# Two gates written out turn by turn, and two expert routings by one flat scan, in a two-layer graph-and-mixture kernel

## The chip, the cores and the metric

The kernel runs on one core of a Trainium2 chip. The metric is the device time of one execution in microseconds (us). The core has five engines that run their own instruction streams: TensorE (PE), VectorE (DVE), ScalarE (ACT), GpSimd (POOL) and SyncE (SP). They meet only at semaphores and at whole-core barriers.

## The reference

The input is `x` with 3125 nodes of 256 features and 50000 edges. The reference makes four steps, each adding to `x`:

```
xn = layernorm(x)
x = x + gnn0(xn, edges) + mix0(xn)          # quaternion GNN, linear attention
x = x + ffn0(layernorm(x))                  # 8 experts, top 1, capacity 489 rows each
xn = layernorm(x)
x = x + gnn1(xn, edges) + mix1(xn)          # edge attention GNN, linear attention
x = x + ffn1(layernorm(x))                  # 16 experts, top 2
```

The change touches what comes before each set of experts. The gate is `logits = layernorm(x) @ gate_w + gate_b`, with 8 columns in layer 0 and 16 in layer 1. The routing finds each node's expert and its rank among the nodes with that expert, in node order. In layer 0, ranks from 489 on are dropped:

```
idx = argmax(softmax(logits));  one_hot = one_hot(idx)
pos = (cumsum(one_hot, axis=0) * one_hot).sum(-1) - 1;  kept = pos < C
```

In layer 1 no row is dropped, and each expert's rows fill whole groups of 256.

## The kernel before

Nodes lie as 125 partitions (R) by 25 columns (NT); a turn is 5 columns (U5), so a pass over the nodes has 5 turns. Only stages that matter here are named, in order of time.

The **edge aggregation of layer 0** ends, and DVE raises the semaphore `placed`. From there POOL writes 12-byte edge records for layer 1 into DRAM. `p_columns` (L867 to L875) issues one indirect DMA for each of 391 columns of 128 edges. This work has no hurry of its own until layer 1's edge stage, and it is dealt out by hand:

```
GATED, EXPERT, TURN1 = 151, 13, 22
BACK, LATER = GATED + EXPERT * NG0, EC - TURN1 * (NT // U5)
```

GATED columns come after `placed`, beside the batch norm and layer 0's gate and routing. EXPERT columns go ahead of each of 8 experts (13 x 8 = 104). BACK to LATER (255 to 281, 26 columns) are issued while the experts' output is added to `x` (the back stage). Then 22 go with each of 5 turns of layer 1's first stage (110).

Barriers (`barrier`, L228 to L240) separate the stages. POOL takes part in all but three of them. It takes part in those behind layer 0's routing, its experts and its back stage, where every engine waits for POOL's last column and drain.

**The gate** (`t_gate`, `a_gate`, `v_gate`, `s_gate`, L1094 to L1135) is a hardware loop over 5 turns. In a turn DVE computes statistics, ACT the square root, and DVE writes five normalised tiles into `xs` in the scratch memory SCR. PE transposes them (L285, by way of two PSUM halves that ACT copies out at L294) and multiplies by the gate weights (L1104). DVE adds the gate bias (L1124) and begins the next turn. `xs` is one buffer: DVE fills it again only when PE has turned it, when SP's DMA to `hrow` has read it, and in layer 1 also when POOL's copy to `XN` (L1143) has. `XN` is kept for the end of the kernel.

**The choice** (`v_choose`) takes the best one or two experts of each node on DVE.

**The routing** (`v_route`, L1204) goes over experts two at a time. `v_count` counts each expert's nodes on a partition, two small matmuls add the counts over partitions, `v_totals` makes start positions, and `v_place` runs a scan for each expert and copies ranks into `pos` by predicate. Then for each of 25 (layer 0) or 50 (layer 1) columns DVE builds two one-hots (L900 for the tile of 128 rows, L901 for the row in it, times the node number), and PE adds their product into one PSUM bank (L906), so that each expert's slot holds its node number. Four buffers of each one-hot stand between DVE and PE. Matmuls of zeros (L912) open and close the bank. `toX` and `idxX`, the addresses of the experts' indirect DMAs, come from the bank.

**The experts** (`p_expert` L1307, `t_expert`, `a_expert`, `v_expert`) follow. For each expert of layer 0, POOL issues its share of columns, 4 gathers of rows for an expert two ahead (L1315), and 4 scatters of result rows (L1324), each behind DVE's evacuation (L1420).

Of the kernel before, what the change touches and what calls it, by code (L numbers as in the profile page):

```python
# [5 lines left out]
ALU = mybir.AluOpType  # L6
# [11 lines left out]
NT = 25  # L18
# [68 lines left out]
def gps_kernel(nc, A, out):  # L87
    ctx = ExitStack()
    with ctx:
# [190 lines left out]
        def t_turn(t, b, i, u):  # L280

            t.wait_ge(S("x_xs"), (b + i) * U5 + (u + 1))
            t.wait_ge(S("x_xT"), freed(b + i, u, 2))
            for h in range(2):
                k = t.transpose(half(u)[:, h, 0:R], xs[:, u, h * 128:(h + 1) * 128], ident[0:R, 0:R])  # L285
            k.then_inc(S("x_turned"), 1)
# [348 lines left out]
        inb = c(2, 2 * NT, dt=I32)  # L635
        run = c(2, EC)
        pos = c(EC)
        bsum = c(2 * NT)
# [15 lines left out]
        SORT = {"r0": 1, "r1": 2}  # L654
        MOVED = {"r0": 0, "r1": K0 * NT}
# [96 lines left out]

        def v_count(v, P, C, *blocks_):

            for n, b in enumerate(blocks_):
                v.tensor_scalar(inb[0:P, n, 0:C], blkF[0:P, 0:C], iota[0:P, ds(b, 1)], 0.0, ALU.is_equal, ALU.add,
                                accum_out=cnt[0:P, ds(b, 1)])
            v.drain()

        def t_count(t, ph, K):  # L760

            P = R
            t.wait_ge(S("s_cnt"), SORT[ph])
            t.matmul(psum[0][:, 0:K], ones[0:P, :], cnt[0:P, 0:K], start=True, stop=True)
            t.matmul(psum[1][0:P, 0:K], tri[0:P, 0:P], cnt[0:P, 0:K], start=True, stop=True
                     ).then_inc(S("s_tot"), 1)

        def v_totals(v, ph, K, gt, fixed=False):

            shift = (128 * gt).bit_length() - 1  # L770
            v.drain().then_inc(S("s_cnt"), 1)
            v.wait_ge(S("s_tot"), SORT[ph])
            v.tensor_scalar(ngI[:, 0:K], psum[0][:, 0:K], float(128 * gt - 1), None, ALU.add)
            v.drain()
            v.tensor_scalar(ngI[:, 0:K], ngI[:, 0:K], shift, None, ALU.logical_shift_right)
            v.drain()
            v.tensor_copy(ngF[:, 0:K], ngI[:, 0:K])
            v.drain()
            v.tensor_tensor_scan(cum[:, 0:K], ones[:, 0:K], ngF[:, 0:K], 0.0, ALU.mult, ALU.add)
            v.drain()  # L780
            v.tensor_tensor(base[:, 0:K], cum[:, 0:K], ngF[:, 0:K], ALU.subtract)
            v.drain()

            v.tensor_scalar(base[:, 0:K], iota[:, 0:K] if fixed else base[:, 0:K], float(128 * gt), None, ALU.mult)
            v.drain()
            P = R
            v.scalar_tensor_tensor(offs[0:P, 0:K], psum[1][0:P, 0:K], -1.0, base[0:P, 0:K], ALU.add, ALU.add)
            v.drain()

        def v_place(v, P, C, G, *blocks_, bases=False, after=0, more=False):  # L790

            def passed(b):

                v.scalar_tensor_tensor(gbF[:, 0:G], iota[:, 0:G], cum[:, ds(b, 1)], gbF[:, 0:G], ALU.is_ge, ALU.add)

            at = slice(after, C)
            for n, b in enumerate(blocks_):
                v.tensor_scalar(inb[0:P, n, at], blkF[0:P, at], iota[0:P, ds(b, 1)], None, ALU.is_equal)
            if not after:
                passed(blocks_[0])  # L800
            v.drain()
            for n, b in enumerate(blocks_):
                v.tensor_tensor_scan(run[0:P, n, at], one_row[0:P, at], inb[0:P, n, at], offs[0:P, ds(b, 1)],
                                     ALU.mult, ALU.add)
            if more:
                v.drain()
                for n, b in enumerate(blocks_):
                    v.tensor_copy(offs[0:P, ds(b, 1)], run[0:P, n, C - 1:C])
            if bases:
                v.scalar_tensor_tensor(bsum[0:P, at], inb[0:P, 0, at], base[0:P, ds(blocks_[0], 1)], bsum[0:P, at],  # L810
                                       ALU.mult, ALU.add)
            v.drain()
            v.copy_predicated(pos[0:P, at], inb[0:P, 0, at], run[0:P, 0, at])
            for n, b in list(enumerate(blocks_))[1:]:
                if not after:
                    passed(b)
                v.drain()
                v.copy_predicated(pos[0:P, at], inb[0:P, n, at], run[0:P, n, at])
            if bases:
                for n, b in list(enumerate(blocks_))[1:]:  # L820
                    v.scalar_tensor_tensor(bsum[0:P, at], inb[0:P, n, at], base[0:P, ds(b, 1)], bsum[0:P, at],
                                           ALU.mult, ALU.add)
            v.drain()

        def v_group_blocks(v, K, G, gblk):

            v.tensor_scalar(gbF[:, 0:G], gbF[:, 0:G], float(K - 1), None, ALU.min)
            v.drain()
            v.tensor_copy(gblk[:, 0:G], gbF[:, 0:G])

# [66 lines left out]
        def v_onehot(v, ph, i, u, T, per):
            col = i * per + u
            v.wait_ge(S("s_used"), freed(i, u, OB, per) + MOVED[ph])
            v.tensor_scalar(ot[:, u % OB, 0:T], iota[0:R, 0:T], tF[:, ds(col, 1)], None, ALU.is_equal)  # L900
            v.tensor_scalar(oq[:, u % OB, :], iota[0:R, 0:128], qF[:, ds(col, 1)], packed[:, ds(col, 1)],  # L901
                            ALU.is_equal, ALU.mult).then_inc(S("s_onehot"), 1)

        def t_move(t, ph, i, u, T, per):
            t.wait_ge(S("s_onehot"), i * per + (u + 1 + MOVED[ph]))
            t.matmul(psum[6][:, 0:T], oq[:, u % OB, :], ot[:, u % OB, 0:T], start=False, stop=False,  # L906
                     skip_group_check=True).then_inc(S("s_used"), 1)
# [185 lines left out]

        def t_gate(t, ph, gw, NX):  # L1094
            if ph == "g0":
                seed(t, "g_lgp")
            with t.Fori(0, NT // U5) as i:
                for u in range(U5):
                    t_turn(t, BEFORE[ph], i, u)
                t.wait_ge(S("g_lg"), GATE[ph] + i + 1)  # L1100
                for u in range(U5):
                    t.wait_ge(S("x_xT"), done(BEFORE[ph] + i, u))
                    for h in range(2):
                        k = t.matmul(psum[2][0:R, u * NX:(u + 1) * NX], xT[:, u, h, :], gw[:, h, :],  # L1104
                                     start=(h == 0), stop=(h == 1))
                    k.then_inc(S("g_lgp"), 1)

        def a_gate(a, ph):
            with a.Fori(0, NT // U5) as i:
                a_sqrt(a, BEFORE[ph], i)  # L1110
                for u in range(U5):
                    a_turned(a, BEFORE[ph], i, u, lambda: a.wait_ge(S("g_lgp"), freed(GATE[ph] + i, u, U5)))

        def v_gate(v, ph, gb, NX, keep):
            if ph == "g0":
                seed(v, "g_lg", n=1)
            with v.Fori(0, NT // U5) as i:
# [1192 lines left out]
```

## Time and profile before

| what | value |
|---|---|
| median of 3 runs | 3227.16 us (3220.72 to 3227.48) |
| the profiled execution's own time | 3222.44 us |
| its span, first to last instruction | 3220.5 us |
| PE busy | 2080.8 us (65%) |
| POOL busy | 1969.5 us (61%) |
| DVE busy | 1417.4 us (44%) |
| ACT busy | 932.2 us (29%) |
| granted TensorE clock, mean | 0.78 of full speed |

The numbers come from one profiled execution, and positions are us from its first instruction. No engine is busy throughout: the kernel is a row of stages with different limits, so a busy share says little, and each stage has to be read for what ends it. Register, semaphore and DMA-issuing instructions are not counted as busy, apart from POOL's indirect DMAs, whose descriptors POOL makes itself. A granted clock of 0.50 is 1.2 GHz on TensorE, 1.00 is 2.4 GHz.

### The profile page before, as it was taken

The numbers are of one execution on the slowest core, as the hardware profiler recorded it, in microseconds if no ns is written. First come the engines' busy times: TensorE is split into PE (matmuls) and PEld (weight loads), VectorE is DVE, ScalarE is ACT, GpSimd is POOL, SyncE is SP. The second block draws the span as 40 slices with busy tenths as digits, with TensorE's granted clock in tenths as the row PEclk, the third lists the DMA queues.
The fourth block names the chain that finished last, engine by engine and source line by source line (L and its number), as shares of the span: only waits on it lengthen the run. The fifth ranks groups of instructions, "written<-read, shape, count | busy, mean of one in ns | idle before, by whom it ended". The sixth has DMA issues, their size and how long they took to land.

```text
span 3220.5 us, 32171 instructions
## 1 busy us (share of the span) xinstructions
PE 2080.8 (65%) x7931; PEld 1593.6 (49%) x7931; DVE 1417.4 (44%) x3242; ACT 932.2 (29%) x2397; POOL 1969.5 (61%) x1949
## 2 busy tenths in 40 slices
PE   0679940466667654179927867777777653799970
PEld 0347730345555533157724445555555432688860
DVE  7546630467544434210044435555555675210007
ACT  0324310222232203012204435555555311122220
POOL 3777777777777767756665667776677410244430
PEclk6789975687777765589968877878878775799995
DMA  5110000433444321033210023333334300366642
GB/s 143 25 25 2 2 2 1 137 118 114 122 125 130 117 20 46 1 115 118 89 47 17 17 57 101 94 94 93 93 94 90 30 16 24 124 194 192 203 146 109
DMA packets 140227, 264.60 MB, mean 82 GB/s; under 512 B 56678, under 2 KB 73933, under 8 KB 138959
## 3 DMA queue, kind: packets, MB, share of 16 engines
q0 software_dynamic: 76864, 143.33, 17.4%
q1 hardware_dynamic: 61944, 113.56, 11.1%
q10 hardware_dynamic: 1300, 6.40, 0.5%
q8 instruction: 41, 0.67, 0.1%
q14 instruction: 78, 0.64, 0.1%
HBM read 226.73 MB, written 36.42 MB: 82 GB/s over the span
## 4 chain that ended last, share of the span: by engine, by line
PE 44%; POOL 20%; DVE 11%; issue 10%; DMA 7%; DVEq 3%; ACT 2%; SPq 2%; POOLq 1%; ACTq 0%
POOL slot L874 17%; PE bank L1362 8%; PE bank L1877 8%; PE bank L1372 8%; PE bank L964 5%; DMA SCR<-tab,slots 5%; PE bank L1865 3%; PE bank L1855 3%; POOL SCR L932 2%; PE bank L1573 1%; PE bank L1578 1%; SPq L1996 1%; DVE SCR L1745 1%; DVE WD L1768 1%; POOLq L234 1%
## 5 line engine op out<-in xcount | busy, mean ns | idle before, releaser
L874 POOL DMA_INDIRECT slot<-rec,place x782 | 816.8, 1044 | 303.4 <-issue 237.7
L1722 POOL DMA_INDIRECT SCR<-tab,slots x440 | 438.3, 996 | 192.8 <-issue 126.7
L932 POOL DMA_INDIRECT SCR<-tab,slots x416 | 434.7, 1045 | 133.8 <-issue 97.5
L964 PE MATMUL bank<-SCR 128*125 128x256 f32 x832 | 293.2, 513 | 324.7 <-DMA SCR<-tab,slots 290.9
L964 PEld LDWEIGHTS bank<-SCR 128*125 128x125 f32 x832 | 198.7, 251 | 390.7 <-issue 271.9
L1420 DVE TENSOR_TENSOR xnT<-bank,xnT 128x256 f32<-128x256 f32 x112 | 47.6, 425 | 561.0 <-PE bank L1372 561.0
L1362 PE MATMUL bank<-xnT,SCR 128*128 128x256 f32 (+1 forms) x896 | 276.9, 464 | 21.6 <-ACT xnT L1394 13.5
L980 DVE TENSOR_TENSOR AGG<-AGG,bank 125x256 f32 x416 | 175.4, 422 | 260.9 <-PE bank L964 230.1
L1877 PE MATMUL bank<-SCR,WD 128*125 128x258 f32 x880 | 285.2, 491 | 0.1
L1372 PE MATMUL bank<-SCR 128*128 128x256 f32 x1152 | 261.0, 383 | 18.5 <-ACT SCR L1401 18.5
L1362 PEld LDWEIGHTS bank<-xnT,SCR 128*128 128x128 f32 x896 | 233.5, 322 | 59.2 <-issue 30.8
L1324 POOL DMA_INDIRECT yt<-xnT,toX x112 | 111.1, 992 | 232.9 <-DVE xnT L1420 202.5
L1372 PEld LDWEIGHTS bank<-SCR 128*128 128x128 f32 x1152 | 214.9, 190 | 59.2 <-ACT SCR L1401 23.2
L1877 PEld LDWEIGHTS bank<-SCR,WD 128*125 128x125 f32 x880 | 211.7, 252 | 62.8 <-ACT WD L1836 10.0
L1401 ACT ACTIVATE SCR<-bank,SCR 128x256 f32<-128x256 f32 (+1 forms) x224 | 120.0, 536 | 309.8 <-PE bank L1362 309.8
L1865 PE MATMUL bank<-ident,WD 125*128 125x125 f32 x440 | 99.8, 394 | 155.8 <-DVE WD L1768 155.8
L1777 DVE SCALAR_TENSOR_TENSOR AGG<-AGG,SCR,bank 125x258 f32 x220 | 106.3, 483 | 209.8 <-PE bank L1877 209.4
L1811 ACT ACTIVATE SCR<-SCR 128x125 f32<-128x125 bf16 x440 | 133.6, 387 | 216.8 <-DVE SCR L1738 216.8
L952 ACT ACTIVATE SCR<-SCR,slots 128x125 f32<-128x125 bf16 x416 | 126.3, 386 | 241.8 <-DVE SCR L940 239.7
L1315 POOL DMA_INDIRECT xnT<-hrow,idxX x112 | 109.1, 974 | 126.0 <-DVEq L236 82.5
L1865 PEld LDWEIGHTS bank<-ident,WD 125*128 125x128 f32 x440 | 74.9, 203 | 170.4 <-DVE WD L1768 170.4
L285 PE MATMUL bank<-ident,SCR 125*128 125x125 f32 x200 | 57.6, 429 | 119.4 <-DVE SCR L269 110.7
(314 smaller groups left out, 3413.9 us busy)
## 6 DMA issues: line engine op xcount, KB each, us to landing
SCR<-in_L_ffn_w SPq DMA_DIRECT2D x80, 512.0 KB
SCR<-in_L_ffn_w SPq DMA_DIRECT2D x16, 1024.0 KB
SCR<-tab,slots POOLq DMA_INDIRECT x856, 2.8
slot<-rec,place POOLq DMA_INDIRECT x782
XN<-in_edge_attr SPq DMA_DIRECT2D x48, 256.0 KB
hrow<-SCR SPq DMA_DIRECT2D x10, 625.0 KB
SCR<-yt ACTq DMA_DIRECT2D x10, 625.0 KB
xnT<-in_L_ffn_b SPq DMA_DIRECT2D x48, 128.0 KB
```

The lines of the kernel that those rows point to most:

```text
L874: p.indirect_dma_start(table, bass.IndirectOffsetOnAxis(ap=place[0:lanes, c:c + 1], axis=0), rec[0:lanes, c, :], None).then_inc(S(f"sent{q ...
L932: p.indirect_dma_start(g0[:, u, :], None, tab0, bass.IndirectOffsetOnAxis(ap=slots_[:, t, 1:2].bitcast(I32), axis=0)).then_inc(S(f"e0_in{u ...
L952: a.activation(sel[:, t % RING0, :], cmp[:, b % 2, k * R:(k + 1) * R], ACT.Identity, scale=slots_[:, t, 2:3]).then_inc(S("e0_sel"), 1)
L964: t.matmul(psum[2 + n % 4][0:R, 0:D], sel[:, n % RING0, :], g0[:, n % RING0, :], start=True, stop=True).then_inc(S("e0_sum"), 1)
L980: v.tensor_tensor(a, a, psum[2 + n % 4][0:R, 0:D], ALU.add).then_inc(S("e0_acc"), 1)
L1362: j = t.matmul(psum[2 + f % 2][:, 0:128 * GX], w[:, h, :, f], xgT[:, u, h, 0:128 * GX], start=(h == 0), stop=(h == 1))
L1372: j = t.matmul(o, ht[:, f, k * 128:(k + 1) * 128], ew2[:, u, f * D:(f + 1) * D], start=(f == 0), stop=(f == FC - 1))
L1401: a.activation(ht[:, f, 0:128 * GX], psum[2 + f % 2][:, 0:128 * GX], ACT.Relu, bias=eb1[:, u, f:f + 1]).then_inc(S("m_h"), 1)
L1722: p.indirect_dma_start(g1[:, t % (RING1 * TB), :], None, tab1, bass.IndirectOffsetOnAxis(ap=slots_[:, t, 1:2].bitcast(I32), axis=0)).then_ ...
L1811: a.activation(xe[:, q, k, :], far[:, q, k * R:(k + 1) * R], ACT.Identity, bias=gs[:, q, k:k + 1], scale=-BIG).then_inc(S("e1_x"), 1)
L1865: m = t.transpose(psum[4 + j % 2][:, k * 128:k * 128 + R], E1[:, j % 2, k * 128:(k + 1) * 128], ident[0:R, 0:R])
L1877: m = t.matmul(psum[6 + g % 2][0:R, 0:ROW1], Ps[:, j % 2, w * GT1 + k, :], g1[:, (g * GT1 + k) % (RING1 * TB), :], start=(k == 0), stop=(k ...
```

## The change

The gate is written out instead of looped. `v_norm_kept` writes each normalised tile straight into `XN`, PE and SP read it there, and the copy on POOL (`p_keep`) goes. DVE adds turn i - 1's bias behind turn i's normalisation, and the logits alternate between two PSUM banks. PE transposes a turn, multiplies it, and goes on to the next.

The routing compares all experts at once: a flat array of experts x columns (200 elements a partition in layer 0, 800 in layer 1), one scan over it that restarts at each expert, the same two small matmuls, one add, one multiply and one sum over experts. One-hots are built for ten columns at a time with two buffers, and the node number is multiplied into the tile one-hot, the narrow one. The zero matmuls go.

The 391 columns on POOL are dealt out anew: 92 beside batch norm, gate and routing, 17 with each expert (136), then 53 (228 to 281) in the back stage, and 22 a turn as before.

The core of the diff:

```
+        def v_norm_kept(v, b, i):
+            for u in range(U5):
+                v.bn_stats(st6[:, u, :], X[:, i * U5 + u, :])
+            v.drain()
+            for u in range(U5):
+                k = v.bn_aggr(mv[:, u, :], st6[:, u, :])
+            k.then_inc(S("x_var"), 1)
+            v.wait_ge(S("x_sd"), b + i + 1)
+            v.reciprocal(rs[:, :], sd[:, :])
+            v.drain()
+            for u in range(U5):
+                v.tensor_scalar(XN[:, i * U5 + u, :], X[:, i * U5 + u, :], mv[:, u, 0:1],
+                                rs[:, u:u + 1], ALU.subtract, ALU.mult).then_inc(S("x_xs"), 1)
...
 t_gate
-            with t.Fori(0, NT // U5) as i:
-                for u in range(U5):
-                    t_turn(t, BEFORE[ph], i, u)
-                t.wait_ge(S("g_lg"), GATE[ph] + i + 1)
+            for i in range(NT // U5):
+                for u in range(U5):
+                    t_turn(t, BEFORE[ph], i, u, XN[:, i * U5 + u, :])
+                logits(i)
...
 v_gate
+            for i in range(NT // U5):
+                v_norm_kept(v, BEFORE[ph], i)
+                if i >= 1:
+                    logits(i - 1)
+            logits(NT // U5 - 1)
...
 s_gate
-                s.dma_start(tiles(hrow)[:, ds(i * U5, U5), :], xs[:, :, :]).then_inc(S("g_hout"), 16)
+                s.dma_start(tiles(hrow)[:, i * U5:(i + 1) * U5, :], XN[:, i * U5:(i + 1) * U5, :]
+                            ).then_inc(S("g_hout"), 16)
-        def p_keep(p, ph):
...
+        def v_ranks_in_expert(v, ph, K, NX):
+            C = NT * K
+            v.memset(keep, 1.0)
+            v.drain()
+            v.memset(keep[:, :, 0:1], 0.0)
+            v.tensor_tensor(here, choice[:, 0:C].unsqueeze(1).broadcast_to([R, NX, C]),
+                            iota[0:R, 0:NX].unsqueeze(2).broadcast_to([R, NX, C]), ALU.is_equal)
+            v.drain()
+            v.tensor_tensor_scan(upto_e[:, 0:NX * C], keep_e[:, 0:NX * C], at_e[:, 0:NX * C], 0.0, ALU.mult, ALU.add)
+            v.drain().then_inc(S("s_cnt"), 1)
...
 v_route
+            v.tensor_tensor(upto_, upto_, adj[:, 0:NX].unsqueeze(2).broadcast_to([R, NX, C]), ALU.add)
+            v.drain()
+            v.tensor_tensor(upto_, upto_, here, ALU.mult)
+            v.drain()
+            v.tensor_reduce(rank[:, 0:C], upto_.rearrange("p e j -> p j e"), AX_X, ALU.add)
...
+        def v_onehots_of(v, ph, n, first, end, M):
+            w, q = end - first, n % 2
+            if n >= 2:
+                v.wait_ge(S("s_used"), BATCHES[ph] + n - 1)
+            v.tensor_tensor(tiles_, iota[0:R, 0:M].unsqueeze(1).broadcast_to([R, w, M]),
+                            tF[:, first:end].unsqueeze(2).broadcast_to([R, w, M]), ALU.is_equal)
+            v.tensor_tensor(rows_, iota[0:R, 0:128].unsqueeze(1).broadcast_to([R, w, 128]),
+                            qF[:, first:end].unsqueeze(2).broadcast_to([R, w, 128]), ALU.is_equal)
+            v.drain()
+            v.tensor_tensor(tiles_, tiles_, token[:, first:end].unsqueeze(2).broadcast_to([R, w, M]), ALU.mult
+                            ).then_inc(S("s_onehot"), 1)
...
-            t_bounds(t, M, True, (6,))
-            with t.Fori(0, NT * K // U5) as i:
-                for u in range(U5):
-                    t_move(t, ph, i, u, M, U5)
-            t_bounds(t, M, False, (6,)).then_inc(S("s_moved"), 1)
+            for n, (first, end) in enumerate(over(K)):
+                t.wait_ge(S("s_onehot"), BATCHES[ph] + n + 1)
+                for k in range(end - first):
+                    j = t.matmul(psum[6][:, 0:M], oq[:, n % 2, k * 128:(k + 1) * 128], ot[:, n % 2, k * M:(k + 1) * M],
+                                 start=(first + k == 0), stop=(first + k == NT * K - 1))
+                j.then_inc(S("s_used"), 1)
...
-        GATED, EXPERT, TURN1 = 151, 13, 22
+        GATED, EXPERT, TURN1 = 92, 17, 22
```

M is 32 in layer 0 and 80 in layer 1, and OB is 10. In layer 1, `v_bases_of_groups` makes the start positions in six small instructions, and `v_groups_experts` fills the table of group numbers in four more, behind the last one-hots.

## Rows read from the trace of the kernel before

**Rows 1.** Windows by stage: us, busy of each engine (x count), PEclk, DMA share, GB/s.

```profile
1323.00:1372.70 49.70, 0.00 (x0) 0.00 (x0) 0.03 (x1) 0.00 (x0) 34.87 (x36) 0.50 0.02 1
1392.90:1645.00 252.10, 233.71 (x824) 182.65 (x824) 13.59 (x32) 52.65 (x92) 148.93 (x154) 0.97 0.27 89
...
1645.00:1700.50 55.50, 0.00 (x0) 0.00 (x0) 45.41 (x55) 0.00 (x0) 36.37 (x26) 0.50 0.17 59
...
2629.00:2686.30 57.30, 34.42 (x150) 29.30 (x150) 21.56 (x85) 18.41 (x36) 6.27 (x5) 0.50 0.15 56
```

**Rows 2.** The chain that ended last, end of layer 0's routing: start, us, what.

```profile
1353.49 19.15 POOLq L234
1372.67 0.69 DVE xnT L1521
```

**Rows 3.** POOL's timeline, first, one stalled, and last of 151 columns.

```profile
1152.24 1.01 POOL L874 DMA_INDIRECT slot<-rec,place  x1 [12.24 <-DVEq L2168]
...
1166.28 7.11 POOL L874 DMA_INDIRECT slot<-rec,place  x1 [0.30 <-issue]
...
1367.77 0.97 POOL L874 DMA_INDIRECT slot<-rec,place  x1 [0.30 <-issue]
```

**Rows 4.** DVE's timeline: in batch norm, and the last instruction of layer 0's routing.

```profile
1165.73 6.82 DVE L1004 TENSOR_TENSOR AGG<-AGG,SCR 125x6400 f32<-125x6400 f32 x1
...
1322.54 0.34 DVE L1241 TENSOR_SCALAR idxX<-SCR 128x32 int32<-128x32 f32 x1
```

**Rows 5.** POOL in layer 0's experts: columns in total, then two scatters in the timeline.

```profile
L874 POOL DMA_INDIRECT slot<-rec,place x104 | 100.8, 969 | 33.0 <-issue 33.0
...
1426.46 0.97 POOL L1324 DMA_INDIRECT yt<-xnT,toX  x1 [2.48 <-DVE xnT L1420]
...
1635.80 0.96 POOL L1324 DMA_INDIRECT yt<-xnT,toX  x1 [2.49 <-DVE xnT L1420]
```

**Rows 6.** Back stage: POOL's columns 1, 10 and 26, and DVE behind the barrier.

```profile
1646.21 0.96 POOL L874 DMA_INDIRECT slot<-rec,place  x1 [9.45 <-PEq L236]
...
1658.38 2.03 POOL L874 DMA_INDIRECT slot<-rec,place  x1 [0.31 <-issue]
...
1688.87 1.34 POOL L874 DMA_INDIRECT slot<-rec,place  x1 [0.30 <-issue]
...
1700.60 0.06 DVE L1633 MEMSET SCR<- 125x5 f32 x1 [0.40 <-DVEq L236]
```

**Rows 7.** Layer 1's gate: PE's first turn; DVE's start, and its choice behind turn five.

```profile
2632.99 3.11 PE L285 MATMUL bank<-ident,SCR 125*128 125x125 f32 x10 [18.17 <-DVE SCR L269]
2635.90 4.22 PE L1104 MATMUL bank<-gw,SCR 128*125 128x16 f32 x20
...
2629.26 1.73 DVE L258 BATCH_NORM_STATS2 st<-X 125x6 f32 x5 [0.61 <-DVEq L236]
...
2686.79 0.57 DVE L1164 TENSOR_REDUCE SCR<-LG 125x25 f32<-125x400 f32 x1 [0.61 <-DMA hrow<-SCR]
```

**Rows 8.** Layer 1's routing in the timelines of DVE, PE and POOL.

```profile
2695.44 1.30 DVE L681 MEMSET SCR<- 128x391 f32 x4 [0.19 <-issue]
...
2729.59 0.26 DVE L900 TENSOR_SCALAR SCR<-iota,SCR 125x80 f32<-125x80 f32 x1 [0.36 <-issue]
...
2761.50 0.20 DVE L1233 TENSOR_SCALAR SCR<-spare 128x80 f32<-128x80 f32 x1 [1.24 <-PE bank L912]
...
2730.18 2.43 PE L906 MATMUL bank<-SCR 125*128 125x80 f32 x10 [23.31 <-DVE SCR L901]
...
2763.86 0.97 POOL L1315 DMA_INDIRECT xnT<-hrow,idxX  x1 [82.53 <-DVEq L236]
```

**Rows 9.** DVE by form in layer 1's routing: 400-element compare, 50-element scan.

```profile
L803 DVE TENSOR_TENSOR_SCAN SCR<-SCR 125x50 f32<-125x50 f32 x16 | 4.3, 309 | 1.3 <-issue 1.3
...
L1166 DVE TENSOR_TENSOR SCR<-LG,SCR 125x400 f32<-125x400 f32 x2 | 1.2, 576 | 0.1
```

**Rows 10.** Windows in layer 1's first expert, columns as in rows 1.

```profile
2777.00:2778.00 1.00, 1.00 (x5) 0.92 (x4) 0.00 (x0) 0.19 (x1) 0.00 (x0) 0.82 0.11 25
```

More of the change, by code:

```diff
@@ L284, in t_turn @@
             for h in range(2):
-                k = t.transpose(half(u)[:, h, 0:R], xs[:, u, h * 128:(h + 1) * 128], ident[0:R, 0:R])
+                at = slice(h * 128, (h + 1) * 128)
+                k = t.transpose(half(u)[:, h, 0:R], xs[:, u, at] if rows is None else rows[:, at], ident[0:R, 0:R])
             k.then_inc(S("x_turned"), 1)
@@ L768, in v_totals @@
[L768 to L823, printed above, removed]
@@ L1202, in a_choose @@
             a.activation(z, z, ACT.Exp).then_inc(S("g_ex"), 1)
+        choice = c(2 * NT, rows=R)
+        token = c(2 * NT, rows=R)
+        at_e = c(2 * NT * X1, rows=R)
+        upto_e = c(2 * NT * X1, rows=R)
+        keep_e = c(2 * NT * X1, rows=R)
+        adj = c(X1, rows=R)
+        rank = c(2 * NT, rows=R)
+        rankI = c(2 * NT, rows=R, dt=I32)
+        tileI = c(2 * NT, rows=R, dt=I32)
+        tF = c(2 * NT, rows=R)
+        qF = c(2 * NT, rows=R)
+        xgroupsI, xgroups, xcum, xbase = c(X1, dt=I32), c(X1), c(X1), c(X1)
@@ new lines, in gps_kernel, with by_expert, over @@
+        passed = c(NG1, X1)
+        gbX = c(NG1)
+        OB = 10
+        MT = max(M0, M1)
+        ot = c(2, OB * MT, rows=R)
+        oq = c(2, OB * 128, rows=R)
+        fromF = c(M1)
+        emptyF = c(M1)
+        def by_expert(t, K, NX):
+            return t[:, 0:NX * NT * K].rearrange("p (e j) -> p e j", e=NX)
+        def over(K):
+            return [(n, min(n + OB, NT * K)) for n in range(0, NT * K, OB)]
+        ROUTE = {"r0": 1, "r1": 2}
+        BATCHES = {"r0": 0, "r1": len(over(K0))}
@@ L1207, in v_route @@
             GX = GX0 if K == 1 else GX1
[L1208 to L1217 removed]
+            v_ranks_in_expert(v, ph, K, NX)
@@ new lines, in v_route @@
+            v.drain()
+            v.tensor_scalar(tileI[:, 0:C], rankI[:, 0:C], 7, None, ALU.logical_shift_right)
+            v.tensor_scalar(rankI[:, 0:C], rankI[:, 0:C], 127, None, ALU.bitwise_and)
+            v.drain()
+            v.tensor_copy(tF[:, 0:C], tileI[:, 0:C])
+            v.tensor_copy(qF[:, 0:C], rankI[:, 0:C])
+            v.drain()
+            for n, (first, end) in enumerate(over(K)):
+                v_onehots_of(v, ph, n, first, end, M)
+            if K > 1:
+                v_groups_experts(v, NX, NG1)
```

172 lines of the change are left out of this document (71 added, 101 removed).

## The prediction

> **What bounds the kernel now.** I read the page first, then the chain that ended last, then one table of windows cut at the barriers, then the engines' timelines in the stages that the change touches. The page shows no engine that is busy throughout, so each stage is asked what ends it.
>
> Layer 0's gate and routing end on POOL, not on the work that the change rewrites. DVE is through with the routing at 1322.9 [rows 4]. In the window from 1323 to 1372.7, PE and ACT do nothing and POOL issues columns [rows 1]. The chain goes through POOL's drain to DVE's first instruction behind the barrier at 1372.67 [rows 2]. POOL's 151 columns run from 1152.24 to 1368.74 [rows 3], and the barrier opens 3.9 us behind the last of them. A free column costs 0.97 us and 0.30 us of issue, 1.27 together. Four of the 151 took about 7 us each, and the reader is to see that the one at 1166.28 [rows 3] lies under a 6.82 us two-input instruction of DVE that began at 1165.73 [rows 4].
>
> Layer 0's experts end on PE: 233.7 of 252.1 us busy at clock 0.97 [rows 1]. The back stage ends on DVE: 26 columns are out at 1690.2, and DVE's next stage starts at 1700.60 [rows 6].
>
> Layer 1's gate and routing lie wholly on the path. POOL has nothing to issue and waits 82.5 us for the barrier, and the stage runs from 2629.26 to 2763.86, 134.6 us [rows 7, 8]. The gate's engines take turns: in 57.3 us PE is busy 34.4, DVE 21.6 and ACT 18.4 [rows 1].
>
> **Layer 0, gate and routing.** POOL gives up 59 columns: 59 x 1.27 = 74.9 us, so the last ends at 1368.7 - 74.9 = 1293.8. The batch norm's stalls stay. New are stalls under the one-hots, which are two-input instructions of 320 and 1280 elements. For their price I go to the back stage, where DVE runs such instructions back to back: columns 10 to 26 come 1.906 us apart (1688.87 - 1658.38 over 16), 0.63 us above the free price, 3.2 us lost in each 9.5 us of DVE work [rows 6]. DVE's one-hots of layer 0 are two and a half batches of about 2.5 us (0.49 + 1.49 + 0.49), 6.2 us in all. A third of that is 2.1 us; I take 2.4. The bounds are nothing and the whole 6.2. Release: 1293.8 + 2.4 + 3.9 = 1300.1 in place of 1372.67, -72.5 us.
>
> Is DVE through by then? PE's first transpose of a turn to its last gate product takes 7.13 us (2632.99 to 2640.12) [rows 7], the same in both layers. With the new order PE has no reason to pause between turns. DVE's own turn (statistics at 2629.26 to first tile at 2632.4, four more tiles, a bias) is about 5.3 us, so PE sets the pace. From 1221.7 that gives 3.7 + 5 x 7.13 + 0.5 = 39.9 us for the gate, then 3.9 for the choice, about 6.0 for the flat ranks, 2.5 for the first one-hots, 25 columns x 0.486 = 12.2 of products (one column is two of the ten matmuls in 2.43 us [rows 8]), 1.3 for the addresses: DVE is done near 1287.5. POOL's release covers it by 12.6 us. So the rewriting of layer 0 earns nothing of its own; it is what lets the smaller column share pay. If the cover were gone, each us of DVE would count.
>
> The Trainium skill, page "SBUF — State Buffer", section "Who interferes with whom", says that a DVE instruction with two SBUF inputs holds off a GpSimd instruction that reads SBUF for as long as it lasts. The trace agrees in the 7.11 us column under the 6.82 us instruction [rows 3, 4]. Taken in full the rule makes the 2.4 us above 6.2, and the sum 3.8 us higher.
>
> **Layer 0, experts.** POOL now issues 17 columns, 4 gathers and 4 scatters for an expert: 25 x 1.27 = 31.8 us, against 21 x 1.27 = 26.7 before. PE's expert takes about 30.1 us. Not every expert pays the difference, because POOL is ahead at the start and needs no gathers for the last two. I follow it through in the old trace's positions. The first scatters wait for DVE as before, last one at 1426.46 [rows 5], free again at 1427.7. Then each expert adds 21.6 (columns), 5.1 (gathers), 5.1 (scatters): expert 1 ends at 1459.5, 2 at 1491.3, 3 at 1523.1, 4 at 1554.9, 5 at 1586.7; experts 6 and 7 have no gathers, 1613.4 and 1640.1. The last result tile is ready at 1635.0, so POOL ends 3.3 us later than it did (1635.80 + 0.96 = 1636.8) [rows 5]: +3.3 us. On the way expert 5's scatter is about 12 us late (1586.7 against tiles ready at 1574.8). What waits for it is DVE's reuse of the four output buffers for expert 6, first at 1595.9, and PE behind DVE. The scatter that frees the first of them issues near 1581.6, so PE does not notice.
>
> **Back stage.** 53 columns instead of 26. The 26th starts at 1688.87. Until DVE is done at 1700.2, 5.9 more follow at 1.906 us. The other 21.1 come free, 26.8 us, and the last is over at 1728.0; with 3.9 for the release, 1731.9 in place of 1700.60 [rows 6]. That is +31.3 us: the barrier here waits for POOL, whose 10 us of slack are used up, and everything queued behind it (layer 1's first normalisation) is late by as much. If the barrier went by DVE alone, it would be nothing; without the crowding by DVE, +25.
>
> **Layer 1, gate.** Old: 2629.26 to the choice at 2686.79, 57.5 us [rows 7]. New, by PE's pace: 3.7 + 35.7 + 0.5 = 39.9. Gain 17.6. Bounds: nothing if the turns do not overlap, 57.5 - 30.8 = 26.7 if DVE's 5.3 us set the pace from the second turn on. The waits that take over are ACT's copies, which PE's transposes already wait for inside the 7.13.
>
> **Layer 1, routing.** Old, first memset to first one-hot: 2695.44 to 2729.59, 34.15 us [rows 8]. New: 800-element instructions on DVE. A 400-element one takes 0.576 [rows 9], about 0.16 fixed and 1.04 ns an element, so 0.99; with its drain 1.06. Memset 0.85, compare 1.15, scan. The scan is not in the trace at this length; 50 elements take 0.309 [rows 9], and at 2.1 ns an element (two of 50 in 0.54) it is 1.84 + 0.07; the bounds are 1.0 and 2.9. Then 1.4 for PE's two small products, 6 x 0.25 for the bases, 3 x 1.06 for add, multiply and sum, 0.9 for tile and row: 10.9 us. Gain 23.2.
>
> One-hots and products: old 2729.59 to 2761.50 plus 2.36 to the gather at 2763.86 [rows 8]. New: the first batch takes DVE 0.99 + 1.49 + 0.07 + 0.99 = 3.5; then PE, five batches of 20 matmuls at 0.243 = 24.3 at the clock of now. DVE builds the next batch in that time. End 27.9, plus 2.07. Gain 4.3. The choice is unchanged, 8.65. POOL's copies (6.3 us) were beside other work: nothing.
>
> **Sum.** -72.5 + 3.3 + 31.3 - 17.6 - 23.2 - 4.3 = -83.0. The profiled execution took 3222.4 for a span of 3220.5, so 3139.4. Of the runs, two were about 5 us above it and one 1.7 below, so I add 1.6 and say 3141.
>
> **Rivals.** *PE gets the fast clock.* In both rewritten stages PE stands at 0.50 now [rows 1]; in layer 1's experts it rose to 1.00 at 2777, about 6 us after its work became dense [rows 10]. The new products are dense for 24 us. At 2.4 GHz DVE's batches of 3.5 us set the pace, 5 x 3.5 + 2.5 = 20.0 in place of 27.8, and the gate could drop to its bound, 9 us less: together -17, 3124. Against it: the gate's 7.1 us bursts never raised the clock in ten turns. The Trainium skill, "TensorE: Matmul & The Clock Gate", Part 1, says that the low clock is the default and sustained activity releases it. By it the products, at least, would be fast, 8 us less: 3133.
>
> *POOL sets the experts' pace.* If the late scatters reach PE, seven experts cost 31.8 instead of 30.1 and POOL still ends late: +12 in place of +3.3, and with both one-sided bounds (scan 1.0, stalls 3.8) 3155.
>
> *The gate does not overlap.* If a wait I have not seen keeps the turns apart, layer 1 keeps its 17.6: 3159.
>
> *Slower.* POOL's lateness in the experts opens gaps in PE's work, and the clock falls to 1.2 GHz there. The stage has 233.7 us of matmul at 0.97 [rows 1]; all of it at half the clock would cost 230. It decides from 83 / 230, when over a third of the stage runs slow. 12 us of lateness against 30 us of buffer speak against it.
>
> **Chances.** Forecast (3132 to 3148) 0.55; fast clock (3118 to 3132) 0.22; POOL's pace (3148 to 3157) 0.10; no overlap 0.07; slower 0.03; left over 0.03. Range 3118 to 3158. Within 0.2% is about what a measurement of this kernel can tell from no change. Faster 0.95, same 0.01, slower 0.04.
>
> **What would show it.** Right: 92 columns ending near 1296 and the barrier near 1300, PE's gate turns 7.1 us apart with no idle time for DVE, the back stage about 86 us long with POOL's drain ahead of its end, layer 1's gate and routing near 90 us. Wrong: idle time of PE in the experts put down to DVE's evacuation, DVE done with layer 0's routing behind POOL, or a granted clock of 1.00 in layer 1's routing.

## The result and the profile after

The changed kernel takes 3138.78 us (median of 4, 3137.22 to 3141.18), the kernel before 3227.28 beside it (4 runs, 3220.72 to 3227.48). The ratio is 0.9733, interval 0.9717 to 0.9748. The forecast was 3141 us. The profiled execution took 3139.55 us for a span of 3137.5, so 83.0 us of span are gone.

The windows by stage answer to [rows 1]: us, busy of PE, PE's weight loads, DVE, ACT and POOL (x count of instructions), granted clock, DMA share, GB/s. In order: behind POOL's last column of layer 0, layer 0's experts, back stage while DVE works, back stage behind DVE, layer 1's gate, layer 1's products.

```profile
1297.30:1305.80 8.50, 0.00 (x0) 0.00 (x0) 0.00 (x0) 0.00 (x0) 0.00 (x0) 0.50 0.00 0
1325.60:1567.00 241.40, 233.44 (x823) 182.53 (x824) 13.16 (x31) 52.62 (x92) 175.53 (x181) 0.99 0.28 91
1581.40:1635.30 53.90, 0.00 (x0) 0.00 (x0) 45.52 (x55) 0.00 (x0) 44.43 (x32) 0.50 0.18 60
1635.30:1667.50 32.20, 0.00 (x0) 0.00 (x0) 0.00 (x0) 0.00 (x0) 21.15 (x22) 0.50 0.02 1
2593.80:2633.90 40.10, 33.37 (x150) 29.07 (x150) 21.18 (x85) 12.86 (x32) 0.00 (x0) 0.50 0.21 81
2657.40:2679.00 21.60, 21.60 (x100) 21.40 (x100) 15.42 (x17) 0.00 (x0) 0.00 (x0) 0.50 0.00 1
```

The 49.7 us in which PE, ACT and DVE waited for POOL in layer 0 [rows 1] have shrunk, but not to nothing. In the first row nothing at all is busy for 8.5 us: POOL has issued its last column and the barrier is still shut. DVE itself was done at 1287.3, so its whole wait is 18.5 us. In the fourth, 32.2 us long, DVE is done and POOL alone works. The last two rows are the rewritten stages of layer 1.

The chain that ended last, at the end of layer 0's routing (start, us, what), answers to [rows 2]:

```profile
1281.95 23.83 POOLq L234
1305.80 0.69 DVE xnT L1528
```

POOL's timeline answers to [rows 3, 6, 8]: the first column of the gate stage, the two that were held up under the new one-hots, the last of the 92, the first gather of layer 0, the back stage's first and last column, the first gather of layer 1.

```profile
1153.86 1.01 POOL L806 DMA_INDIRECT slot<-rec,place  x1 [13.01 <-DVEq L2174]
...
1273.91 1.83 POOL L806 DMA_INDIRECT slot<-rec,place  x1 [0.30 <-issue]
1276.04 2.07 POOL L806 DMA_INDIRECT slot<-rec,place  x1 [0.30 <-issue]
...
1296.24 0.97 POOL L806 DMA_INDIRECT slot<-rec,place  x1 [0.30 <-issue]
1306.83 0.97 POOL L1322 DMA_INDIRECT xnT<-hrow,idxX  x1 [9.62 <-PEq L1350]
...
1581.42 0.97 POOL L806 DMA_INDIRECT slot<-rec,place  x1 [8.15 <-PEq L236]
...
1661.89 0.97 POOL L806 DMA_INDIRECT slot<-rec,place  x1 [0.30 <-issue]
...
2681.10 0.97 POOL L1322 DMA_INDIRECT xnT<-hrow,idxX  x1 [113.14 <-DVEq L236]
```

DVE's timeline answers to [rows 4, 6, 7, 8]: end of layer 0's routing, start of layer 1's first stage, start of its gate, its choice, its first memset, its first one-hot, its last address.

```profile
1287.15 0.18 DVE L1247 TENSOR_SCALAR idxX<-SCR 128x32 int32<-128x32 f32 x1
...
1667.56 0.06 DVE L1640 MEMSET SCR<- 125x5 f32 x1 [32.31 <-POOLq L234]
...
2593.83 1.73 DVE L283 BATCH_NORM_STATS2 st<-X 125x6 f32<-125x256 f32 x5 [0.41 <-POOLq L234]
...
2633.92 0.57 DVE L1069 TENSOR_REDUCE SCR<-LG 125x25 f32<-125x400 f32 x1
...
2642.65 0.72 DVE L1150 MEMSET SCR<- 125x800 f32 x1 [0.27 <-issue]
...
2653.88 0.99 DVE L1192 TENSOR_TENSOR SCR<-iota,SCR 125x800 f32<-125x800 f32 x1
...
2679.98 0.20 DVE L1247 TENSOR_SCALAR idxX<-SCR 128x80 int32<-128x80 f32 x1
```

PE's timeline in layer 1, two turns of the gate and the products, answers to [rows 7, 8]:

```profile
2598.78 3.05 PE L301 MATMUL bank<-ident,XN 125*128 125x125 f32 x10 [17.57 <-DVE XN L292]
2601.62 4.22 PE L1014 MATMUL bank<-gw,SCR 128*125 128x16 f32 x20
2605.68 3.06 PE L301 MATMUL bank<-ident,XN 125*128 125x125 f32 x10
...
2657.39 21.62 PE L1255 MATMUL bank<-SCR 125*128 125x80 f32 x100 [9.90 <-DVE SCR L1197]
```

PE's turns start 6.90 us apart, and PE names no wait between them. The products are one unbroken run of 100 matmul records. The trace shows each product as two records, so the 50 products (one for each of 50 columns of nodes) are 100 records of 0.216 us. In layer 0 the 25 products are 50 records and take 10.87 us, the same price for a product 32 wide as here for one 80 wide.

Cut at these instructions, the two spans compare as follows. Before rounding, the last column sums to the 83.0 us.

| stretch | before | after | difference |
|---|---|---|---|
| start to layer 0's gate | 1221.74 | 1222.94 | +1.2 |
| layer 0 gate and routing, to DVE behind the barrier | 150.93 | 82.86 | -68.1 |
| layer 0 experts, to POOL's first back-stage column | 273.54 | 275.62 | +2.1 |
| back stage | 54.39 | 86.14 | +31.8 |
| layer 1, first stage to gate | 928.66 | 926.27 | -2.4 |
| gate | 57.53 | 40.09 | -17.4 |
| choice | 8.65 | 8.73 | +0.1 |
| ranks, to the first one-hot | 34.15 | 11.23 | -22.9 |
| one-hots, products, to the first gather | 34.27 | 27.22 | -7.1 |
| rest | 456.64 | 456.40 | -0.2 |

### The profile page after: what moved, and what is told of

The parts are those of the page before. It is cut to its first block, busy times and chain, and to the rows that moved or that the text cites. A ratio compares the mean times of both kernels' runs of the same rounds, so it can differ in the third digit from the quotient of the medians.

```text
span 3137.5 us, 30896 instructions
## 1 busy us (share of the span) xinstructions
PE 2063.1 (66%) x7923; PEld 1582.5 (50%) x7923; DVE 1382.8 (44%) x2961; ACT 920.2 (29%) x2389; POOL 1970.1 (63%) x1944
## 3 DMA queue, kind: packets, MB, share of 16 engines
q1 hardware_dynamic: 61944, 113.56, 11.3%
## 4 chain that ended last, share of the span: by engine, by line
PE 45%; POOL 21%; issue 10%; DVE 10%; DMA 7%; DVEq 2%; ACT 2%; POOLq 2%; SPq 2%; ACTq 0%; PEldq 0%
POOL slot L806 18%; PE bank L1884 9%; PE bank L1369 9%; PE bank L1379 8%; DMA SCR<-tab,slots 5%; PE bank L873 5%; PE bank L1872 3%; PE bank L1862 3%; POOL SCR L841 3%; POOLq L234 2%; PE bank L1580 1%; PE bank L1585 1%; SPq L2003 1%; DVE SCR L1752 1%; DVE WD L1775 1%
## 5 line engine op out<-in xcount | busy, mean ns | idle before, releaser
L1369 PE MATMUL bank<-xnT,SCR 128*128 128x256 f32 (+1 forms) x896 | 276.6, 464 | 21.6 <-ACT xnT L1401 13.5
L1379 PE MATMUL bank<-SCR 128*128 128x256 f32 x1152 | 261.0, 383 | 18.5 <-ACT SCR L1408 18.5
L1379 PEld LDWEIGHTS bank<-SCR 128*128 128x128 f32 x1152 | 214.9, 190 | 59.2 <-ACT SCR L1408 23.2
L849 DVE TENSOR_TENSOR SCR<-iota,slots 128x1000 bf16<-128x1000 f32 x52 | 62.2, 1197 | 127.2 <-POOLq L234 126.0
```

Source lines behind the costliest of these rows:

```text
L1369: j = t.matmul(psum[2 + f % 2][:, 0:128 * GX], w[:, h, :, f], xgT[:, u, h, 0:128 * GX], start=(h == 0), stop=(h == 1))
L1379: j = t.matmul(o, ht[:, f, k * 128:(k + 1) * 128], ew2[:, u, f * D:(f + 1) * D], start=(f == 0), stop=(f == FC - 1))
```

## The experiments

Three questions: does each part of the change earn what the sum gave it, why does layer 0's barrier open 8.6 us behind POOL's last column and not 3.9, and why does the clock stay at 0.50 under unbroken products. Times are medians; each ratio is to runs of the kernel before on the same chip.

**The new code with the old split** (`e1_old_split`).

```diff
-        GATED, EXPERT, TURN1 = 92, 17, 22
+        GATED, EXPERT, TURN1 = 151, 13, 22
```

> The changed kernel with the old shares of columns: 151 ahead of layer 0's routing barrier, 13 in each expert, 22 in each of layer 1's first turns. If the smaller share alone opens layer 0's barrier earlier, POOL is again the last one there: its last column 59 x 1.27 = 74.9 us later than the changed kernel's 1297.2, and the barrier near 1376 to 1380. The experts give back 2.1 and the back stage 31.7 us: 3139.6 + 74.9 - 33.8 = 3181, or 3176 if the release takes 3.9 us as in the kernel before instead of the 8.6 of the changed one. Rival, the rewritten gate and routing of layer 0 shorten it by themselves: barrier near 1306, time near 3139.6 - 33.8 = 3106.

Measured: 3173.98 us, ratio to before 0.9847 (0.9830 to 0.9864). POOL's last column and first gather, then DVE behind the barrier:

```profile
1373.83 0.97 POOL L806 DMA_INDIRECT slot<-rec,place  x1 [0.31 <-issue]
1379.77 0.97 POOL L1322 DMA_INDIRECT xnT<-hrow,idxX  x1 [4.96 <-PEq L1350]
...
1378.74 0.69 DVE L1528 TENSOR_TENSOR xnT<-WD,attb 128x512 f32<-128x512 f32 x1 [89.05 <-POOLq L234]
```

DVE now waits 89 us for POOL. The rewritten code of layer 0 earns nothing by itself, as the prediction had it. Of the 49 us that are left, 47.4 are the gate and routing of layer 1 (134.60 to 87.25). The release is 3.94 us again (1374.80 to 1378.74).

**The old code with the new split** (`e2_old_code_new_split`), the same line of the diff the other way round, in the kernel before.

> The kernel before with the new shares 92, 17, 22 and nothing else. POOL's last column ends near 1296, DVE is done with the old routing near 1323, so DVE opens the barrier near 1324: 48.5 us less in layer 0, 2.1 more in the experts, 31.7 more in the back stage: 3222.4 - 48.5 + 33.8 = 3207.7. If the rewriting gave nothing that the split needs, it would be 3222.4 - 66.9 + 33.8 = 3189.

Measured: 3202.75 us, 0.9943 (0.9926 to 0.9959). DVE's last address and POOL's first gather:

```profile
1325.37 0.18 DVE L1241 TENSOR_SCALAR idxX<-SCR 128x32 int32<-128x32 f32 x1
...
1326.69 0.97 POOL L1315 DMA_INDIRECT xnT<-hrow,idxX  x1 [29.82 <-PEq L1343]
```

POOL waits 29.8 us, and DVE opens the barrier. Split alone 0.6% less, code alone 1.5%, both 2.7%. The remaining 0.6%, some 18 us, is earned only together: with the old code DVE is done at 1325.6, with the new one POOL sets 1305.8. Counted from the gate's start, layer 0's gate and routing take 100.9 and 82.9 us. The time is 5 us under the forecast, about as far as the stretch from layer 1's first stage to its gate lies under the kernel before (922.9 against 928.7), which this edit does not touch.

**The new kernel with the old gate** (`e3_old_gate`). The loops of PE, ACT, DVE and SP and POOL's copy all come back. Shown are DVE's loop and the copy.

```diff
-            for i in range(NT // U5):
-                v_norm_kept(v, BEFORE[ph], i)
-                if i >= 1:
-                    logits(i - 1)
+            with v.Fori(0, NT // U5) as i:
+                v_norm(v, BEFORE[ph], i, kept)
+                v.wait_ge(S("g_lgp"), done(GATE[ph] + i, U5 - 1))
...
+            p_keep(p, "g1")
```

> The changed kernel with the old gate: the loop over five turns, one bank of logits, normalising into the turn's buffer and POOL's copy. Layer 1's gate goes back from 40.1 to about 57.5 us, +17.4. In layer 0 DVE is done 17.4 us later, at 1304.7, still not behind the barrier at 1305.8: nothing. 3139.6 + 17.4 = 3157. Rival, layer 0's end goes by DVE too: up to 3174. Rival, the barrier of layer 0 moves with what POOL does 8.6 us before it and not with DVE: same 3157, but the profile shows the barrier where it was.

Measured: 3159.51 us, 0.9807 (0.9790 to 0.9823). PE's first two turns in layer 1:

```profile
2600.79 3.11 PE L301 MATMUL bank<-ident,SCR 125*128 125x125 f32 x10 [18.27 <-DVE SCR L269]
2603.70 4.22 PE L1016 MATMUL bank<-gw,SCR 128*125 128x16 f32 x20
2612.23 3.11 PE L301 MATMUL bank<-ident,SCR 125*128 125x125 f32 x10 [4.31 <-DVE SCR L269]
```

PE waits 4.3 us for DVE in each turn, and turns are 11.44 us apart instead of 6.90. Layer 1's gate and routing take 104.74 us (2597.07 to 2701.81) against 87.27: 17.5 us. In layer 0 DVE is done at 1305.6, and the barrier opens at 1307.49, 8.59 us behind POOL's last column. The gate's gain is all layer 1's. The medians differ by 20.7 us (3159.51 and 3138.78, taken on different chips), 3 more than the stage.

**25 and 28 columns in layer 1's turns** (`e4_turn25`, `e7_turn28`).

```diff
-        GATED, EXPERT, TURN1 = 92, 17, 22
+        GATED, EXPERT, TURN1 = 92, 17, 25        # 28 in the other
```

> The changed kernel with 25 instead of 22 columns in each of layer 1's first five turns, so 38 instead of 53 in the back stage. If the back stage waits for POOL, it gets 15 x 1.27 = 19.1 us shorter. Each of the five turns gives POOL 3.8 us more against 3.3 to 6.2 us in which it waits for DVE now: 0 to 2 us later in all. 3139.6 - 19.1 + 1 = 3121.5. Rival, POOL sets the pace of those turns once they hold 25: 5 x 3.8 = 19 us given back, 3139.

> 28 columns in each of layer 1's first five turns, 23 in the back stage. The back stage then ends by DVE at 1635.6 as with 26 columns in the kernel before: 31.7 us less than in the changed kernel. With 25 in a turn (e4_turn25) the turns kept their length. 28 are 7.6 us more than 22, against 3.3 to 6.2 us of waiting: if that wait is all the room there is, 1.4 to 4.3 us a turn are given back, 14 in all: 3138.8 - 31.7 + 14 = 3121. Rival, what POOL does behind the columns is not needed at once: 3107.

Measured: 3115.37 us with 25 (0.9672, 0.9655 to 0.9688) and 3114.79 with 28 (0.9669, 0.9652 to 0.9686). With 25, POOL's last column of the back stage and DVE behind the barrier:

```profile
1640.89 0.97 POOL L806 DMA_INDIRECT slot<-rec,place  x1 [0.30 <-issue]
...
1645.34 0.06 DVE L1640 MEMSET SCR<- 125x5 f32 x1 [11.97 <-POOLq L234]
```

DVE waits 12.0 instead of 32.3 us. The back stage is 20.4 us shorter (86.14 to 65.74), for 15 x 1.27 = 19.1 of columns and 1.2 of release. The turns, from one start of DVE's statistics to the next, kept their length (35.7, 36.7, 37.0, 37.3 us against 35.9, 36.8, 37.1, 37.2). The time is 6 us under the forecast: the back stage gave 1.3 more than forecast, and the stretch to layer 1's gate took 922.6 us, the low end of where it lies without any change to it. With 28 DVE ends the back stage (0.43 us of waiting), but the turns are 36.0, 37.8, 40.0 and 38.1 us long, and from the first stage to the gate it takes 933.5 us, where the eleven kernels of up to 25 columns took 922.6 to 928.8. The back stage's further 11.3 us are given back there: POOL's 28 x 1.27 = 35.6 us and its 3.5 us of copies are more than a turn of 37. ACT now waits 20.5 us for POOL's copies behind the columns, and with 22 or 25 columns it doesn't wait for them. The time lies between the two forecasts, 3121 and 3107.

**81, 17, 29** (`e8_81_17_29`).

> 81 columns ahead of layer 0's barrier, 17 in each expert, 29 in each of layer 1's turns, 29 in the back stage. Layer 0: last column near 1283.2, DVE done at 1287.3. With the 8.6 us that the release took in each run of 92 columns POOL still opens the barrier, near 1291.8, 14 us earlier; with 3.9 us DVE opens it near 1287.8, 18 earlier. Back stage: by DVE, 31.7 us less. The turns give back 2.7 to 5.6 us each if POOL's wait is all the room, 20 in all: 3138.8 - 14 - 31.7 + 20 = 3113. Rival, there is more room: 3093.

Measured: 3105.68 us, 0.9636 (0.9620 to 0.9652). POOL's last column of the gate stage, DVE behind the barrier, and what ACT waited for in layer 1's first turns (us in total, times, longest):

```profile
1284.85 0.96 POOL L806 DMA_INDIRECT slot<-rec,place  x1 [0.30 <-issue]
...
1293.51 0.69 DVE L1528 TENSOR_TENSOR xnT<-WD,attb 128x512 f32<-128x512 f32 x1 [4.83 <-POOLq L234]
...
ACT SCR L310 <- POOL xnT L1691: 24.4, 8, 6.5
```

The release took 7.70 us, neither of the two figures. ACT's wait for POOL's copies, 20.5 us with 28 columns, is 24.4 with 29, and from the first stage to the gate it takes 938.1 us, some 12 more than in the changed kernel. The time is 7 us under the first forecast and 13 over the rival's: about 8 of the 20 us were room. Against 28 columns layer 0 gains 14.9 us (11 columns and 0.9 of release) and the turns lose 4.7, which leaves 10.2; the medians differ by 9.1.

**What the release goes by** (`e10_gated95`, `e11_padded`).

```diff
-        GATED, EXPERT, TURN1 = 92, 17, 22
+        GATED, EXPERT, TURN1 = 95, 17, 22
```
```diff
+            for _ in range(12):
+                p.sem_inc(S("holds_waits"), 1)
             p_columns(p, 1, 0, GATED, slot1)
```

> The changed kernel with 95 instead of 92 columns ahead of layer 0's barrier, 50 in the back stage. The release behind POOL's last column took 8.59 us in each of the runs of 92 columns, 7.70 with 81, 3.94 with 151. Theory one, it goes by the place of the last column in POOL's batches of eight (151 and 95 are both seven beyond a multiple of eight): 3.9 us, so the barrier opens 3.8 - 4.7 = 0.9 us earlier than with 92, and with 3 x 1.27 less in the back stage the time is 3134. Theory two, it goes by where the barrier stands in POOL's program: another number, anywhere from 3.5 to 8.6, and the time 3134 to 3139.

> The changed kernel with twelve semaphore increments, on a semaphore that nobody waits for, ahead of POOL's 92 columns, and nothing else. If the 8.59 us of the release go by the number of columns, they stay. If they go by where the barrier stands in POOL's program, they change, to anything from 3.5 to 8.6. The time is within 5 us of the changed kernel's 3138.8.

Measured: 3139.58 us with 95 (0.9745, 0.9720 to 0.9770), 3142.12 in a single execution with the increments. The last column of the gate stage on POOL and DVE behind the barrier, with 95 and then with the increments:

```profile
1300.16 0.97 POOL L806 DMA_INDIRECT slot<-rec,place  x1 [0.30 <-issue]
...
1309.96 0.69 DVE L1528 TENSOR_TENSOR xnT<-WD,attb 128x512 f32<-128x512 f32 x1 [22.51 <-POOLq L234]
```

```profile
1299.45 0.97 POOL L806 DMA_INDIRECT slot<-rec,place  x1 [0.30 <-issue]
...
1309.01 0.69 DVE L1528 TENSOR_TENSOR xnT<-WD,attb 128x512 f32<-128x512 f32 x1 [18.46 <-POOLq L234]
```

Neither theory holds. 95 columns give 8.83 us, not 3.9, and twelve more instructions ahead, the one displacement tried, leave 8.59 to the hundredth. Set out by columns, the figures lie on a line: 7.70 with 81, 8.59 with 92, 8.83 with 95, which is 0.08 us a column. The back stage gives the same slope: 3.48 with 38, 4.46 with 50, 4.70 with 53. A third theory, that POOL's drain costs 0.08 us for each indirect DMA issued since some point, fits these six. It doesn't fit 151 columns, which it would give 13.4 us, and which took 3.93 and 3.94 in two kernels. Nor does it fit the barrier behind layer 0's experts, where POOL comes last too: from its last scatter to its next column it takes 9.45 us behind the stage's 168 indirect DMAs [rows 6], but 8.15 behind 200 (the row at 1581.42). What sets the release stays open; the line holds inside each of the two stages and between 81 and 95, or 38 and 53, columns.

**Matmuls that nobody reads** (`e5_warm`, `e6_warm_fit`).

```diff
+        def t_warm(t, n):
+            for k in range(n):
+                t.matmul(psum[7][0:R, :], ident[0:R, 0:R], XN[:, 2 * (k % 8):2 * (k % 8) + 2, :], start=True, stop=True)
...
+            t_warm(t, 20)        # 14
             t_counts(t, ph, K, NX)
+            t_warm(t, 18)        # 11
...
                 j.then_inc(S("s_used"), 1)
+                t_warm(t, 1)         # only in the second kernel
```

All of it applies to layer 1 alone (the conditions are left out here, and the comments are added). Each added matmul, like each product, is two records of the trace, so 38 of them are 76 records.

> The changed kernel with 38 matmuls whose result nobody reads (125 x 512, into a free bank) in the time in which PE waits in layer 1's routing: 20 behind the gate, 18 behind the two count products. The 100 products took 21.6 us with PE busy throughout and the granted clock at 0.50. Theory A, the clock rises under the added matmuls and the products hold it: DVE's batches of 3.5 us set their pace, 4 to 6 us less, and the first expert starts at the fast clock, 2.5 less: near 3132. Theory B, it rises and falls back under the products, which as they are don't hold it: 3136 to 3139. Theory C, it does not rise, and the added matmuls (0.9 us each at the slow clock) stand in the way of the counts and the products: 3145 to 3155.

> As e5_warm, with the added matmuls cut to the time that PE has: 14 behind the gate, 11 behind the count products, and one behind each of the first four batches of products. In e5_warm the granted clock rose to 1.00 under them, 40 products took 4.6 us, and after a gap of 1.3 us it fell to 0.50 under the other 60. Theory, one added matmul per batch fills the time in which PE waits for DVE, and the clock stays: DVE's batches, 3.4 us apart, set the pace, 4 x 3.4 + 2.3 = 15.9 in place of 21.6, 3138.8 - 5.7 = 3133. Rival, the clock falls all the same: two or three us less, 3136.

Measured: 3144.77 us for the first (0.9764, 0.9744 to 0.9785), 3135.31 for the second (0.9731, 0.9715 to 0.9747). The first kernel's windows: added matmuls, then the first 40 records of the products, then, behind a gap of 1.3 us, the other 60, with two single microseconds of them.

```profile
2626.00:2630.00 4.00, 4.00 (x7) 1.90 (x7) 3.17 (x8) 0.00 (x0) 0.00 (x0) 0.50 0.02 4
2630.00:2634.00 4.00, 4.00 (x8) 1.60 (x7) 3.48 (x9) 0.00 (x0) 0.00 (x0) 0.79 0.00 0
2634.00:2638.00 4.00, 4.00 (x11) 1.74 (x10) 3.10 (x8) 0.22 (x1) 0.00 (x0) 1.00 0.00 0
...
2662.00:2666.60 4.60, 4.58 (x41) 4.43 (x39) 2.22 (x2) 0.00 (x0) 0.00 (x0) 1.00 0.00 0
2667.90:2680.10 12.20, 12.19 (x60) 11.80 (x60) 8.66 (x11) 0.00 (x0) 0.00 (x0) 0.55 0.00 1
...
2668.00:2669.00 1.00, 1.00 (x10) 1.00 (x10) 1.00 (x2) 0.00 (x0) 0.00 (x0) 1.00 0.00 0
2670.00:2671.00 1.00, 1.00 (x7) 1.00 (x6) 0.93 (x2) 0.00 (x0) 0.00 (x0) 0.50 0.00 0
```

The second kernel's window over all its products and the four added matmuls between them:

```profile
2655.00:2671.00 16.00, 15.83 (x108) 12.41 (x108) 15.27 (x18) 0.00 (x0) 0.00 (x0) 1.00 0.00 1
```

Under the added matmuls the clock rose from 1.2 to 2.4 GHz, and a record of the products then took 0.115 us in place of 0.216. Left to themselves the products lost it again. It fell about 1.3 us after PE had resumed behind the 1.3 us gap, and stayed down for the 11 us that were left, with PE busy all the time. With one added matmul behind each batch they kept it, and took 15.95 us (2655.11 to 2671.06), as forecast. Such a matmul does two things, it fills the gap and it puts 512 columns in place of nothing. Which of the two keeps the clock was not told apart. Of the 5.7 us gained there 1.2 were lost again, since DVE waited 2.34 us for the counts in place of 1.15: 14 were too many. Theory B of the first run holds for the mechanism. Its size did not: an added matmul took 0.87 us at the fast clock (18 in 15.69), where the expectation had 0.9 at the slow one. At the slow clock 0.86 us is one record, so one matmul costs 1.71. The products began 11.8 us later in the stage than in the changed kernel, ran 3.5 faster, and the stage took 95.53 us in place of 87.27.

**Five columns at a time** (`e9_five_columns`).

```diff
-        OB = 10
+        OB = 5
```

> The changed kernel with one-hots five columns at a time instead of ten. PE's products are the bound (100 in 21.6 us without a pause), and the first batch, 3.5 us, is all that stands ahead of them. A batch of five takes DVE about 0.58 + 0.82 + 0.58 = 2.0, so PE starts 1.5 us earlier: 3137.3. Rival, the fixed cost of instructions makes DVE (2.0 to 2.2 us for five columns) as slow as PE (2.16): no change or slower, 3139 to 3141.

Measured: 3138.59 us, 0.9737 (0.9712 to 0.9763): no change. PE starts 1.1 us earlier in the stage and takes 22.45 us in place of 21.62. The stage is 0.3 us shorter.

**Both** (`e12_both`): `81, 17, 29` and the added matmuls, 12, 11 and one for each batch.

> The shares 81, 17, 29 with the added matmuls of e6_warm_fit (12 behind the gate of layer 1, where 14 made the counts 2.3 us late). The shares alone measured 3105.7, the added matmuls alone took 3.5 us off, the counts give another 1.2: 3101. Rival, the gain of the added matmuls needs the 14: 3103 to 3106.

Measured: 3100.56 us (3099.02 to 3102.03), 0.9626 (0.9602 to 0.9650), the fastest of all, 1.2% under the changed kernel. DVE waits 0.74 us for the counts, in place of 2.34 and 1.15, and layer 1's gate and routing take 81.18 us (2559.17 to 2640.35).

## Why the prediction was right

**Layer 0, gate and routing.** Predicted -72.5, measured -68.1. The columns were right: from the first to the end of the last, 216.5 us before and 143.4 after, 73.1 less. The two held-up columns cost 0.86 and 1.10 us above the free price, 2.0 against the 2.4 taken. The Trainium skill's rule on two-input instructions ("SBUF — State Buffer", "Who interferes with whom"), taken in full, had given 6.2; this trace bears out that columns are held up under such instructions, and a third of the size: of layer 0's nine one-hot instructions only the two with 1280 elements held one up. DVE was done at 1287.3 against 1287.5 predicted, which is two errors that cancel: it began 1.2 us later, and the products took 10.9 us in place of 12.2. The step that failed is "3.9 for the release": it was read off a stretch of 151 columns and took 8.6 us with 92, and the barrier opened at 1305.8 and not near 1300. Why it differs stays open (`e10_gated95`, `e11_padded`). In the back stage the same term read 3.9 against 4.7.

**Experts.** +3.3 predicted, +2.1 measured. PE was busy 233.4 us, as before, at clock 0.99. From its first to its last matmul of the stage it took 252.3 us, 252.0 before, so the late scatters did not reach it.

**Back stage.** +31.3 predicted, +31.8 measured, POOL's drain ahead of its end. `e4_turn25` took 15 columns away and got 20.4 us back, so the stage does wait for POOL.

**Layer 1's gate.** -17.6 predicted, -17.4 measured, 17.5 by `e3_old_gate`. Turns are 6.9 us apart. "No idle time for DVE" was loosely put: DVE waits 1.4 us for PE in each turn, as it must where PE sets the pace.

**Ranks.** -23.2 predicted, -22.9 measured. The scan of 800 elements took 1.82 us against 1.84 + 0.07. The reduction over experts took 1.66, not 1.06: by form, in the routing, the scan, the compare and the reduction (count, busy us and mean ns, idle before):

```profile
L1156 DVE TENSOR_TENSOR_SCAN SCR<-SCR 125x800 f32<-125x800 f32 x1 | 1.8, 1824 | 0.1
L1216 DVE TENSOR_REDUCE SCR<-SCR 125x50 f32<-125x800 f32 x1 | 1.7, 1656 | 0.1
L1153 DVE TENSOR_TENSOR SCR<-SCR,iota 125x800 f32<-125x800 f32 x1 | 1.0, 995 | 0.1
```

It reads the experts as the inner dimension, across the rows of the scan. That the order of reading is what makes it slower was not tried.

**One-hots and products.** -4.3 predicted, -7.1 measured: the matmul was over-sized. Its 0.243 us is the 2.43 us of a group of ten records, divided by ten [rows 8]. In such a group, too, records start 0.215 us apart, and the rest is the tail of the last one, which an unbroken run pays once: 21.6 us instead of 24.3. The trace of before could have told it.

**Where the total comes from.** The release was 4.7 us worse, the products 2.7 better, the stretch that the change does not touch 2.4 better. The last is no effect: in the eleven kernels with up to 25 columns in a turn that stretch took 922.6 to 928.8 us. That the total comes to the predicted 83.0 to a tenth is luck: the errors of the terms cancel, and one that helps is no effect of the change.

**The rivals.** *The fast clock* was the one that the Trainium skill spoke for ("TensorE: Matmul & The Clock Gate", Part 1: sustained activity releases the clock). By it the products had been fast; the trace shows 21.60 us busy out of 21.60 at 0.50, so here the measurement decides against it. What set the pace of the products was PE at 1.2 GHz, as the forecast had it. `e6_warm_fit` prices what it would have been worth in the products: 5.7 us, where the prediction had 7.8. *POOL's pace in the experts*, *no overlap* and *slower* are excluded by the experts' row of windows and by the gate's turns.

## What to carry to other kernels

- When a helper engine's filler work is dealt out by hand between barriers, price one item and ask at each barrier who comes last. Here an item costs 1.27 us where POOL is last and nothing where it is not. Of 59 that left layer 0, 32 cost nothing (in the experts, but for 2 us) and 27 came back in the back stage. A share that moves to a place with no room moves the wait with it.
- Rewriting the engine that does not set the end pays only together with the step that moves the other one out of its way. Try code and split apart before crediting either.
- A term carried over from one stretch to another (a release, a matmul's price) should come from the stretch most like it. Read a price from start to start inside a run, not from a short group's length. A busy engine is no promise of the fast clock.

## What the hardware did that was not expected

- PE's clock stayed at 1.2 GHz through 21.6 us of products (125 x 80) with PE never idle, and rose some 5.5 us into added matmuls (125 x 512). It fell again under products, 1.3 us after PE had resumed from a gap of 1.3 us. So a PE that is never idle is not enough to raise it. What of these matmuls counts, and what part the gap had in the fall, was not tried.
- The release of a barrier behind POOL's indirect DMAs is not a constant: 7.70, 8.59 and 8.83 us behind 81, 92 and 95 columns, 3.48, 4.46 and 4.70 behind 38, 50 and 53, but 3.94 behind 151. For one number of columns it is the same to 0.02 us in every kernel.
